# A selective-scan kernel on one Trainium2 core: the seed ahead of the exponentials, and semaphores per PSUM bank

## Chip, core and metric

The kernel runs on one core of a Trainium2 chip. The metric is device time in microseconds from the first to the last instruction as the runtime sees it; lower is better.

## What is computed

Two layers on images of 256 channels. Layer 0 is window attention with routing, followed by an MLP; layer 1 is a convolution followed by a selective scan over all 56 x 56 pixels of each of 8 images. The change lies in the scan of layer 1 alone:

```python
dt = softplus(dt_raw @ w_dt + dt_bias)
A = -exp(A_log)
def step(h, inp):
    xt, dtt, Bt, Ct = inp
    dA = exp(dtt[:, :, None] * A)
    h = dA * h + (dtt * xt)[:, :, None] * Bt[:, None, :]
    y = einsum('bdn,bn->bd', h, Ct)
    return h, y
```

There are 512 channels d and 64 states n for each; the state h is carried from one pixel to the next.

## The kernel before

The program runs in five phases one after the other: projections, routing, attention and MLP, the scan, and the output projection. `phase_scan` takes the images row by row: 56 rows of tokens (`y`). A row is cut into 16 units (`u`), one for each group of 32 channels, and a unit into 8 steps (`j`): four stretches of 14 pixels times two halves, each half with two pairs of images. A step thus has two scans, one for each pair (`i`), and there are 7168 steps in all. Two images share the 128 partitions, 64 states each.

Each engine has its own instruction stream, written out in the order of steps; a semaphore's count tells the others how far it is. In slot j:

- TensorE (`outer`, line 1605) multiplies x and B into `wB_ps`, a PSUM tile of two buffers (`j % 2`) with two banks each, one bank for each pair. Four matmuls, two for each bank. Before them it waits until `scanned` says that both scans of step j - 2 are over, since they read the same buffer. Then it computes the arguments of the exponentials of the next unit (`spread`, line 1618, two matmuls into the two buffers of `dt_ps`, each after the exponentials that read the buffer before), in odd slots contracts earlier states with C (`contract`, line 1631), and does one piece of work for the row two ahead (`row_steps`): in 36 of the 128 slots of a row this is a tap of the convolution (line 1650), nine in a run of 16 slots, so that units 0, 2, 4 and 6 have one in every slot and units 1, 3 and 5 one at their head.
- ScalarE computes four exponentials for the next unit (`decay`, line 1740; a fill is two of them, so there are two fills in a slot, `FPJ` = 2), copies a contraction out of PSUM in even slots (`take_fan`, line 1752), and writes the seed of step j (`seed`, line 1730): the state at the end of the step two before, put in front of each channel's 14 products in `wB_ps`, so that the scan starts from it. For j = 0 and 1 the state comes from `carry`. The seed waits for the products of its step (`wB_ready`). It stands between the two fills of the slot. The first fill of a unit also waits until all scans of the unit before the current one are over, since they read the buffer of `dA` that it writes. ScalarE's row work (gelu, softplus in pieces, copies) is at the end of the slot.
- VectorE runs the two scans (`scan`, line 1543), after `seeded` and `wB_ready`. A scan reads decays from `dA` and products with seeds from one bank of `wB_ps` and writes the states `hs`, a ring of four.
- GpSimd keeps the last states of a row (`keep_carry`, line 1392), masks and folds the contractions, and does part of the row work.
- SP issues all loads and stores, among them `load_x` (line 1284) for the next unit and `load_bc` for the next row.

`scanned` and `wB_ready` count one for each step: `scan` increments after its second scan, `outer` after its fourth matmul. In the last two rows there is no row two ahead, and so no row work on any engine.

## Time and profile before

| | us |
|---|---|
| median of 3 runs | 27324.6 (27315.9 to 27339.3) |
| profiled execution, its own time | 27305.2 |
| its span, first to last instruction | 27303.4 |
| VectorE busy | 20056.7 (73%) |
| TensorE matmul busy | 21728.1 (80%) |
| ScalarE busy | 17230.1 (63%) |
| GpSimd busy | 9824.9 (36%) |

The profile is one execution. Busy time is the union of an engine's instructions; the span of a matmul includes its passage through the array, so that matmuls overlap each other and a busy TensorE can still be short of its peak. Idle time is counted in front of the instruction that ended it, with what released that instruction. A timeline merges neighbouring instructions of one line into one row, `x4` for four of them. A window's columns are its length in us, then the busy us (and instructions) of TensorE's matmuls, of its weight loads, of VectorE, ScalarE and GpSimd, then TensorE's granted clock as a share of full speed, the DMA share and GB/s.

### The profile page before, as it was taken

To read this page: it belongs to the slowest core of one execution; us is meant where nothing else is said; L and a number is where in the kernel's file an instruction comes from. 1 tells how busy PE (TensorE), PEld (TensorE's weight loads), DVE (VectorE), ACT (ScalarE), POOL (GpSimd) and SP (SyncE) were. 2 spreads that over 40 slices of the span, in tenths; PEclk is the share of its full clock that TensorE was granted. 3 is DMA by queue.
4 is the path that set the end of the run, shared out by engine and by line. 5 is a ranking of instruction groups with operands and counts; after the bars stand their busy time and mean duration, and the time that the engine had idled before them with its cause. 6 is when DMAs were issued, how large, how long until landed. Compare 5 with 4: busy or idle time off the path is not lost. (4 is left out here: it accounts for less than half of the span.)

```text
span 27303.4 us, 548101 instructions
## 1 busy us (share of the span) xinstructions
PE 21728.1 (80%) x140484; PEld 11632.0 (43%) x140484; DVE 20056.7 (73%) x24099; ACT 17230.1 (63%) x48102; POOL 9824.9 (36%) x22607
## 2 busy tenths in 40 slices
PE   8777777775888888888888888888888888887555
PEld 5455555552444444444444444444444444443333
DVE  4566666664888888888888888888888888889222
ACT  3344444344777777777777777777777777777111
POOL 0000000003444444444444444444444444444111
PEclk9888888887999999999999999999999999999777
DMA  4322222222222222222222222222222222221222
GB/s 150 98 74 72 72 74 73 72 69 56 50 51 50 51 53 51 51 53 51 50 53 51 51 53 51 51 51 51 51 52 51 51 51 51 51 51 26 77 75 74
DMA packets 4199800, 1634.23 MB, mean 60 GB/s; under 512 B 3415553, under 2 KB 3942530, under 8 KB 4196499
## 3 DMA queue, kind: packets, MB, share of 16 engines
q1 hardware_dynamic: 4196499, 1596.75, 24.7%
q8 instruction: 1275, 20.89, 0.3%
q14 instruction: 2026, 16.60, 0.2%
HBM read 1084.70 MB, written 511.12 MB: 58 GB/s over the span
## 5 line engine op out<-in xcount | busy, mean ns | idle before, releaser
L1543 DVE TENSOR_TENSOR_SCAN s_hs<-s_dA,s_wB_ps 128x480 f32<-128x480 f32 x14336 | 15464.4, 1136 | 3131.9 <-ACT s_wB_ps L1730 2701.1
L1740 ACT ACTIVATE s_dA<-s_dt_ps,s_A_sb 128x224 f32<-128x224 f32 x28672 | 11432.0, 463 | 4223.8 <-PE s_dt_ps L1618 2941.1
L1605 PE MATMUL s_wB_ps<-s_x_diag,s_b_rows 126*128 126x224 bf16 x28672 | 6955.3, 400 | 1968.3 <-DVE s_hs L1543 1818.6
L1605 PEld LDWEIGHTS s_wB_ps<-s_x_diag,s_b_rows 126*128 126x128 bf16 x28672 | 3107.3, 122 | 6140.0 <-DVE s_hs L1543 4578.0
L1618 PE MATMUL s_dt_ps<-s_dt_rows,s_pick 72*128 72x448 bf16 x14336 | 4589.4, 385 | 1005.0 <-ACT s_dA L1740 993.9
L1401 POOL TENSOR_TENSOR s_own<-s_fan,s_mask 128x224 f32<-128x224 f32 x3584 | 2257.0, 630 | 8003.7 <-ACT s_fan L1752 7996.0
L1631 PE MATMUL s_fan_ps<-s_hs,s_c_cols 128*32 128x224 f32 x57344 | 3802.0, 382 | 2.6 <-DVE s_hs L1543 2.3
L1618 PEld LDWEIGHTS s_dt_ps<-s_dt_rows,s_pick 72*128 72x128 bf16 x14336 | 1874.7, 131 | 2760.8 <-ACT s_dA L1740 2080.7
L1631 PEld LDWEIGHTS s_fan_ps<-s_hs,s_c_cols 128*32 128x32 f32 x57344 | 1690.7, 111 | 1474.0 <-issue 1045.5
L942 ACT ACTIVATE b_probs<-b_scores,b_neg_max 128x256 f32<-128x256 f32 x1568 | 722.0, 473 | 2053.4 <-DVE b_neg_max L699 2053.4
L1650 PE MATMUL s_row_ps<-s_x_halo,s_conv_diag 128*128 128x440 f32 (+1 forms) x4032 | 1941.0, 566 | 74.4 <-DMA s_conv_diag<-CD 74.4
L687 DVE SCALAR_TENSOR_TENSOR b_lepe<-b_v_halo,b_lepe_k,b_lepe 128x432 f32<-128x432 f32 (+2 forms) x2688 | 1607.7, 668 | 0.0
L1730 ACT ACTIVATE s_wB_ps<-s_hs 128x64 f32<-128x64 f32 x5376 | 1564.5, 291 | 10.1 <-PE s_wB_ps L1605 10.1
L1405 POOL TENSOR_TENSOR s_three<-s_own 128x96 f32<-128x96 f32 x3584 | 1318.9, 368 | 280.8
L1752 ACT ACTIVATE s_fan<-s_fan_ps 128x224 f32<-128x224 f32 x3584 | 1342.9, 375 | 3.6 <-PE s_fan_ps L1631 3.6
L696 DVE TENSOR_REDUCE b_row_max<-b_scores 128x4 f32<-128x1024 f32 x392 | 478.7, 1221 | 1015.2 <-PE b_scores L796 1014.5
L661 POOL TENSOR_TENSOR b_rstd<-b_var_eps,b_half 112x4 f32<-112x4 f32 x56 | 57.0, 1019 | 3205.9 <-DVE b_var_eps L98 3205.9
L796 PE MATMUL b_scores<-b_k_sel,b_q_blk 128*128 128x256 f32 x3136 | 927.7, 445 | 320.9 <-DMA b_k_sel<-KT 212.2
L1413 POOL TENSOR_TENSOR s_two<-s_three,s_own 128x32 f32<-128x32 f32 x3584 | 1049.5, 293 | 0.0
L1417 POOL TENSOR_TENSOR s_y_sb<-s_two 128x32 f32<-128x32 f32 x3584 | 903.7, 252 | 315.4 <-POOL s_two L1413 67.3
L860 PE MATMUL b_tail_ps<-b_w_sb,b_hid 128*112 128x256 f32 x3584 | 875.7, 401 | 98.5 <-ACT b_hid L969 98.5
L1650 PEld LDWEIGHTS s_row_ps<-s_x_halo,s_conv_diag 128*128 128x128 f32 x4032 | 707.9, 193 | 547.6 <-issue 376.5
(190 smaller groups left out, 21779.0 us busy)
## 6 DMA issues: line engine op xcount, KB each, us to landing
s_x_diag<-XR SPq DMA_DIRECT2D x6272, 36.0 KB
s_x_halo<-XI SPq DMA_DIRECT2D x224, 672.0 KB, 4.4
s_conv_diag<-CD SPq DMA_DIRECT2D x224, 576.0 KB, 5.5
b_k_sel<-KT SPq DMA_DIRECT2D x1568, 64.0 KB, 1.8
b_v_sel<-VN SPq DMA_DIRECT2D x1568, 64.0 KB, 2.2
DTR<-s_dts SPq DMA_DIRECT2D x1344, 56.0 KB, 3.7
XR<-s_xs SPq DMA_DIRECT2D x2352, 32.0 KB, 1.9
s_dt_rows<-DTR SPq DMA_DIRECT2D x896, 84.0 KB
```

What stands on the lines that cost most here:

```text
L687: step = nc.vector.scalar_tensor_tensor(grid, src, tap, grid, ALU.mult, ALU.add)
L1401: nc.gpsimd.tensor_tensor(own[:, :, :], fan[st % 2][:, :, :], mask[:, :].rearrange("p (d t) -> p d t", d=1).broadcast_to([P, GD, TAU]), AL ...
L1405: nc.gpsimd.tensor_tensor(three[:, :, :], own[:, :, 0:3], own[:, :, 3:6], ALU.add).then_inc(folded, 1)
L1413: nc.gpsimd.tensor_tensor(two[:, 1, :], three[:, :, 2], own[:, :, 6], ALU.add).then_inc(folded, 1)
L1543: last = nc.vector.tensor_tensor_scan(hs[:, j % RING, i, :, :].rearrange("p d t -> p (d t)"), dA[u % 2][:, st, HP * half + i, :, :].rearra ...
L1605: last = nc.tensor.matmul(by_time[:, 1 + TAU * g:1 + TAU * g + TAU, :], b_rows[v][:, (NG * st + g) * PAIRS_B + p, :], x_diag[u % 2][:, :, ...
L1618: nc.tensor.matmul(dt_ps[:, f % 2, 0:T].rearrange("p (d n) -> p d n", d=2), pick[:, 2 * f // QD, :], dt_rows[v][:, d:d + 2, :], start=True ...
L1631: last = nc.tensor.matmul(fan_ps[32 * p:32 * p + 32, 0:GD * TAU], c_cols[v][:, NST * p + st, g, :, :].rearrange("k h t -> k (h t)"), hs[:, ...
L1650: step = nc.tensor.matmul(row_ps[:, 0:T].rearrange("p (b w) -> p b w", w=W)[:, :, lo:hi], conv_diag[:, CK * ky + kx, :], x_halo[:, ky, :, ...
L1730: nc.scalar.activation(start, state, ACT.Copy).then_inc(seeded, 1)
L1740: step = nc.scalar.activation(dA[u % 2][:, :, :, d, 1:SL].rearrange("n s p t -> n p s t"), dt_ps[:, f % 2, i * T // 2:(i + 1) * T // 2].re ...
L1752: nc.scalar.activation(fan[st % 2][:, :, :].rearrange("p d t -> p (d t)"), fan_ps[:, 0:GD * TAU], ACT.Copy).then_inc(fan_taken, 1)
```

## The change

The seed of step j now stands at the head of ScalarE's slot, in front of both fills, where it stood between them. `scanned` and `wB_ready` count one for each bank, two for each step: each scan increments, and the second matmul of each bank. TensorE waits in front of each bank's two matmuls for the scan of that bank alone, two steps earlier. The others wait for the same steps as before with doubled counts; SP's two waits on `wB_ready` now count `seeded`.

```diff
 def load_bc(y, v):
-    wait(sp, wB_ready, TILES * (y - 1) + 1 if ... else 0)
+    wait(sp, seeded, TILES * (y - 1) + 1 if ... else 0)
 # SP, row_of_tokens, before load_x
-                        wait(sp, wB_ready, NJ * unit)
+                        wait(sp, seeded, NJ * unit)
 def keep_carry(y, u, half):
-                pool.wait_ge(scanned, NJ * (NDG * y + u) + j + 1)
+                pool.wait_ge(scanned, 2 * NJ * (NDG * y + u) + 2 * j + 2)
 def scan(y, u, j):
-                dve.wait_ge(wB_ready, K + 1)
+                dve.wait_ge(wB_ready, 2 * K + 2)
...
                 for i in range(HP):
-                    last = nc.vector.tensor_tensor_scan(
+                    nc.vector.tensor_tensor_scan(
                         hs[:, j % RING, i, :, :].rearrange("p d t -> p (d t)"),
                         dA[u % 2][:, st, HP * half + i, :, :].rearrange("p d t -> p (d t)"),
-                        wB_ps[:, j % 2, i, 0:GD * SL], 0.0, ALU.mult, ALU.add)
-                last.then_inc(scanned, 1)
+                        wB_ps[:, j % 2, i, 0:GD * SL], 0.0, ALU.mult, ALU.add).then_inc(scanned, 1)
 def outer(y, v, u, j):
-                wait(pe, scanned, K - 1)
                 for i in range(HP):
+                    wait(pe, scanned, 2 * K + i - 3)
...
-                last.then_inc(wB_ready, 1)
+                    last.then_inc(wB_ready, 1)
 def contract(y, v, u, st):
-                pe.wait_ge(scanned, 2 * q + 2)
+                pe.wait_ge(scanned, 4 * q + 4)
 def seed(y, u, j):
-                act.wait_ge(wB_ready, K + 1)
+                act.wait_ge(wB_ready, 2 * K + 2)
 def decay(unit, u, first, last):
-                        wait(act, scanned, NJ * (unit - 1))
+                        wait(act, scanned, 2 * NJ * (unit - 1))
 # ScalarE, row_of_tokens
-                        if u + 1 < NDG or more:
-                            decay(NDG * y + u + 1, (u + 1) % NDG, FPJ * j, FPJ * j + 1)
                         seed(y, u, j)
                         if u + 1 < NDG or more:
-                            decay(NDG * y + u + 1, (u + 1) % NDG, FPJ * j + 1, FPJ * j + FPJ)
+                            decay(NDG * y + u + 1, (u + 1) % NDG, FPJ * j, FPJ * j + FPJ)
```

On ScalarE, at the end of a unit (steps j = 7 and j = 0 of the next), before; the write of `s_wB_ps` is the seed, the writes of `s_dA` are the exponentials:

```order
L1730 ACTIVATE s_wB_ps<-s_hs 128x2x32 [waits s_wB_ready]
L1735 REGISTER_ALU
L1740 ACTIVATE s_dA<-s_dt_ps,s_A_sb 128x4x4x14 [waits s_dt_spread]
L1740 ACTIVATE s_dA<-s_dt_ps,s_A_sb 128x4x4x14
L1735 ISA
L67 REGISTER_ALU [waits s_dt_spread]
L1740 ACTIVATE s_dA<-s_dt_ps,s_A_sb 128x4x4x14 [waits s_scanned]
L1740 ACTIVATE s_dA<-s_dt_ps,s_A_sb 128x4x4x14
L1723 REGISTER_ALU
L67 ISA [waits s_wB_ready]
L1730 ACTIVATE s_wB_ps<-s_carry 128x2x32 [waits s_carried]
```

The same place in the changed kernel (line numbers there are one lower):

```order
L1739 ACTIVATE s_dA<-s_dt_ps,s_A_sb 128x4x4x14 [waits s_dt_spread]
L1739 ACTIVATE s_dA<-s_dt_ps,s_A_sb 128x4x4x14
L1722 ISA
L67 ISA [waits s_wB_ready]
L1729 ACTIVATE s_wB_ps<-s_carry 128x2x32 [waits s_carried]
L1734 ISA
L1739 ACTIVATE s_dA<-s_dt_ps,s_A_sb 128x4x4x14 [waits s_scanned,s_dt_spread]
L1739 ACTIVATE s_dA<-s_dt_ps,s_A_sb 128x4x4x14
L1734 REGISTER_ALU
L1739 ACTIVATE s_dA<-s_dt_ps,s_A_sb 128x4x4x14 [waits s_dt_spread]
```

The seed of step 0 has moved in front of the exponentials that wait for `s_scanned`.

On TensorE, one plain slot before; `s_wB_ps` are the outer products, `s_dt_ps` the spread:

```order
L67 REGISTER_ALU
L1605 MATMUL s_wB_ps<-s_x_diag,s_b_rows 128x7x32 [waits s_scanned]
L1605 MATMUL s_wB_ps<-s_x_diag,s_b_rows 128x7x32 x3
L67 REGISTER_ALU
L1618 MATMUL s_dt_ps<-s_dt_rows,s_pick 128x448 [waits s_dA_ready]
```

And in the changed kernel:

```order
L67 ISA
L1604 MATMUL s_wB_ps<-s_x_diag,s_b_rows 128x7x32 [waits s_scanned]
L1604 MATMUL s_wB_ps<-s_x_diag,s_b_rows 128x7x32
L67 REGISTER_ALU
L1604 MATMUL s_wB_ps<-s_x_diag,s_b_rows 128x7x32 [waits s_scanned]
L1604 MATMUL s_wB_ps<-s_x_diag,s_b_rows 128x7x32
L67 REGISTER_ALU
L1617 MATMUL s_dt_ps<-s_dt_rows,s_pick 128x448 [waits s_dA_ready]
```

The third matmul of the step has a wait of its own, and a register instruction in front of it.

On VectorE, one step before (the scans are named SCALAR_TENSOR_TENSOR here):

```order
L1537 REGISTER_ALU
L1543 SCALAR_TENSOR_TENSOR s_hs<-s_dA,s_wB_ps 128x480 [waits s_fanned,s_wB_ready,s_seeded]
L1543 SCALAR_TENSOR_TENSOR s_hs<-s_dA,s_wB_ps 128x480
```

And in the changed kernel:

```order
L1537 REGISTER_ALU
L1538 ISA [waits s_seeded]
L1543 SCALAR_TENSOR_TENSOR s_hs<-s_dA,s_wB_ps 128x480 [waits s_fanned,s_wB_ready]
L1543 SCALAR_TENSOR_TENSOR s_hs<-s_dA,s_wB_ps 128x480
```

One instruction for the sequencer has come in front of each step's scans.

## Rows read from the trace of the kernel before

**Rows 1.** The page's groups: busy us, mean ns | idle before, releaser.

```profile
L1543 DVE TENSOR_TENSOR_SCAN s_hs<-s_dA,s_wB_ps 128x480 f32<-128x480 f32 x14336 | 15464.4, 1136 | 3131.9 <-ACT s_wB_ps L1730 2701.1
L1605 PE MATMUL s_wB_ps<-s_x_diag,s_b_rows 126*128 126x224 bf16 x28672 | 6955.3, 400 | 1968.3 <-DVE s_hs L1543 1818.6
L1605 PEld LDWEIGHTS s_wB_ps<-s_x_diag,s_b_rows 126*128 126x128 bf16 x28672 | 3107.3, 122 | 6140.0 <-DVE s_hs L1543 4578.0
```

**Rows 2.** Waits over the span: us in total, times, longest us.

```profile
DVE s_hs L1543 <- ACT s_wB_ps L1730: 2701.1, 2907, 19.8
...
DVE s_hs L1543 <- PE s_wB_ps L1605: 375.5, 349, 1.4
```

**Rows 3.** Windows: plain unit, tap unit, units 7-15, whole row, last row but one.

```profile
14954.52:14973.35 18.83, 15.51 (x117) 7.27 (x114) 17.15 (x16) 14.65 (x46) 7.62 (x22) 1.00 0.29 93
14973.35:14993.69 20.34, 19.88 (x128) 10.49 (x128) 17.15 (x16) 14.04 (x45) 7.62 (x22) 1.00 0.18 33
15072.02:15266.10 194.08, 154.46 (x1057) 72.50 (x1054) 158.35 (x150) 159.03 (x447) 109.50 (x243) 0.95 0.21 44
14934.24:15266.10 331.86, 280.91 (x1912) 136.52 (x1910) 278.38 (x262) 259.21 (x758) 162.82 (x397) 0.97 0.24 52
24656.57:24956.97 300.40, 236.61 (x1793) 112.08 (x1792) 275.01 (x257) 225.91 (x705) 123.31 (x356) 0.99 0.15 30
```

**Rows 4.** Timeline of a plain unit: start, us, instructions, idle before.

```profile
15002.68 4.29 DVE L1543 TENSOR_TENSOR_SCAN s_hs<-s_dA,s_wB_ps 128x480 f32<-128x480 f32 x4 [0.20 <-ACT s_wB_ps L1730]
...
15004.93 0.93 PE L1605 MATMUL s_wB_ps<-s_x_diag,s_b_rows 126*128 126x224 bf16 x4
...
15005.66 0.58 PE L1618 MATMUL s_dt_ps<-s_dt_rows,s_pick 72*128 72x448 bf16 x2
15006.09 0.79 ACT L1740 ACTIVATE s_dA<-s_dt_ps,s_A_sb 128x224 f32<-128x224 f32 x2 [0.72 <-PE s_dt_ps L1618]
15006.77 0.28 ACT L1730 ACTIVATE s_wB_ps<-s_hs 128x64 f32<-128x64 f32 x1
15006.97 0.79 ACT L1740 ACTIVATE s_dA<-s_dt_ps,s_A_sb 128x224 f32<-128x224 f32 x2
...
15007.17 4.29 DVE L1543 TENSOR_TENSOR_SCAN s_hs<-s_dA,s_wB_ps 128x480 f32<-128x480 f32 x4 [0.20 <-ACT s_wB_ps L1730]
```

**Rows 5.** Timeline where a unit begins (its first scan at 15012.52).

```profile
15011.49 0.79 ACT L1740 ACTIVATE s_dA<-s_dt_ps,s_A_sb 128x224 f32<-128x224 f32 x2 [1.63 <-DVE s_hs L1543]
...
15012.17 0.23 ACT L1730 ACTIVATE s_wB_ps<-s_carry 128x64 f32<-128x64 f32 x1
...
15012.52 2.20 DVE L1543 TENSOR_TENSOR_SCAN s_hs<-s_dA,s_wB_ps 128x480 f32<-128x480 f32 x2 [1.07 <-PE s_wB_ps L1605]
```

**Rows 6.** Timeline of TensorE over two slots of a tap unit.

```profile
15015.28 0.92 PE L1605 MATMUL s_wB_ps<-s_x_diag,s_b_rows 126*128 126x224 bf16 x4
15016.00 0.58 PE L1618 MATMUL s_dt_ps<-s_dt_rows,s_pick 72*128 72x448 bf16 x2
...
15017.17 0.92 PE L1605 MATMUL s_wB_ps<-s_x_diag,s_b_rows 126*128 126x224 bf16 x4
...
15020.28 0.35 PE L1605 MATMUL s_wB_ps<-s_x_diag,s_b_rows 126*128 126x224 bf16 x1
```

**Rows 7.** Timeline around a logarithm on ScalarE (two table loads).

```profile
15133.76 1.28 ACT L1806 ACT_TABLE_LOAD   x1
...
15135.65 1.28 ACT L1740 ACT_TABLE_LOAD   x1
...
15137.98 1.15 DVE L1543 TENSOR_TENSOR_SCAN s_hs<-s_dA,s_wB_ps 128x480 f32<-128x480 f32 x1 [2.72 <-ACT s_wB_ps L1730]
```

**Rows 8.** Timeline after the gelu: the scan, and TensorE's products behind it.

```profile
15082.66 4.29 DVE L1543 TENSOR_TENSOR_SCAN s_hs<-s_dA,s_wB_ps 128x480 f32<-128x480 f32 x4 [3.94 <-ACT s_wB_ps L1730]
...
15085.15 1.68 PE L1605 MATMUL s_wB_ps<-s_x_diag,s_b_rows 126*128 126x224 bf16 x4
```

**Rows 9.** Window after the gelu; PEclk 0.50 is the granted clock.

```profile
15084.00:15087.00 3.00, 3.00 (x8) 1.06 (x6) 2.95 (x3) 1.14 (x5) 1.48 (x4) 0.50 0.00 0
```

More of the change, by code:

```diff
@@ L1264, in load_bc @@
                 wait(sp, b_stored, 32 * NSP * NSP * (y + 1))
-                wait(sp, wB_ready, TILES * (y - 1) + 1 if not isinstance(y, int) or y > 0 else 0)
+                wait(sp, seeded, TILES * (y - 1) + 1 if not isinstance(y, int) or y > 0 else 0)
                 for x in range(TAU):
```

## The prediction

> **What bounds the kernel now.** I read the waits of the whole span first. The scan on VectorE runs 14336 times, is busy 15464 us and stands idle 3132 us before it [rows 1]; 2701 us of that ended when ScalarE had written a seed, 376 us when TensorE had [rows 2]. The diff touches no other phase, so this idle time is all that there is to win.
>
> Then I read stretches of a plain unit in order of time [rows 4]. One step is two scans. Four scans without a gap take 4.29 us, and the overlap of two neighbours is 0.08, so a step costs 2.11 us when VectorE never waits, and a unit of eight steps 16.9. The trace shows 18.83 for a plain unit [rows 3]. Every second step waits 0.20, and the reader can walk the ring that makes it: a scan of the earlier step ends at 15004.82 (two of the four from 15002.68), the outer products start at 15004.93 (0.11 later) and end 0.93 later, the spread starts behind them, the exponentials run at 15006.09, the seed only at 15006.77, and the scan two steps on starts at 15007.17. That is 2.35 us from the end of one scan to the start of the scan two steps later, where 2.11 are free. The seed's operands were there at 15005.86; it stood 0.9 us behind a spread and two exponentials that it doesn't need.
>
> At the end of each unit it is worse [rows 5]: the first exponentials of a slot 0 may only start when the last scan of the unit before has ended (15011.49, after 1.63 us of idle time), the seed of that step is behind them, and VectorE waits 1.07.
>
> Third, the units with a convolution tap in every slot, 20.34 us [rows 3]. There TensorE's starts are back to back [rows 6]: a slot without contraction takes 1.89 us (15015.28 to 15017.17), one with it 3.11 (to 15020.28), 5.00 for two steps against 4.22 on VectorE. TensorE is the bound there, not the seed.
>
> Fourth, units 7 to 15, where ScalarE also does the gelu, the logarithms and the copies of the row two ahead [rows 3]: a logarithm with its two table loads takes 3.1 us and leaves VectorE 2.72 idle [rows 7]; the gelu leaves 3.94 [rows 8].
>
> **The change, part by part.** *The seed ahead of the exponentials.* It adds and removes no ScalarE work: one seed and four exponentials per slot in either order. The wait it is now the first to meet (both banks' products) ends before the wait it passes (the spread), since TensorE issues the spread behind the outer products. So the engine never waits for the seed where it could have computed exponentials; these start later by the seed's own issue, 0.20 us (15006.77 to 15006.97 [rows 4]), and nobody waits for that unless TensorE's next spread is at the door. *The semaphores per bank.* TensorE may fill bank 0 while bank 1 is still being scanned, so only two of the four outer products lie behind the scan's end: four end after 0.93 and one takes 0.40 [rows 1, 4], so they start 0.18 apart and two end after 0.58. The new ring is 0.11 + 0.58 + 0.07 (a product's end to ScalarE's start, an estimate from the distance between spread and exponentials) + 0.28 for the seed + 0.12 to the scan = 1.16 us. Against 2.11 it leaves 0.95 us of slack: in plain steps VectorE is the bound.
>
> *Slot 0.* The seed is done before the last scan ends, so the 1.07 go. The exponentials still wait for that scan; they release the next two spreads about 0.9 and 1.55 us after it, TensorE's contraction follows, and the outer products of slot 2 come at 3.8, their seed at 4.15, against 4.22 when VectorE wants it. I charge 0.1 per unit: 17.0.
>
> *New waits.* TensorE now waits a second time inside each step, VectorE has one more sequencer instruction before the scans and one more increment. Behind TensorE's wait stand the other bank's products, the spread, the contraction and the tap; before the change all of them stood behind the same moment, the end of both scans, so none can start later, only the issue itself can cost. SP's loads for the next unit wait for a count of seeds instead of products, at most half a microsecond later; today the products' idle time was ended by the scan in 1819 of 1968 us [rows 1], so the loads are not late, and a unit of 17 us leaves them time. For VectorE the row says that two scans of different steps, with a wait between them, follow as closely as two of one step (four in 4.29), so I take nothing. For TensorE the price lies between nothing, since spreads with a wait of their own follow the products without a gap in [rows 6], and 0.11 + 0.122 us (from a scan's end to the first product, and one weight load [rows 1]) if the second pair's load can't be fetched ahead. I take nothing, as [rows 6] is the same engine in the same state, and keep 0.232 as the end of the range.
>
> *The sum, row of tokens by row.* There are 56; 54 carry work for a later row, the last two (300.4 us [rows 3] and about the same) consist of plain units.
> Plain units 1, 3, 5: 18.83 - 17.0 = 1.8; three of them 5.4 us a row.
> Tap units 0, 2, 4, 6: TensorE stays the bound at 4 x 5.00 less a little for two spreads that no longer wait, 19.9 for 20.34: 0.45, four of them 1.8.
> Units 7 to 15: 194.1 us now [rows 3]. Nine floors of 16.9 are 152.1, so 42.0 above. The plain ring is 9 x 1.95 = 17.5 of it and goes, but for 0.9 at slots 0. The other 24.5 are the long ScalarE blocks and what follows them. Such a block now meets a seed that has 0.95 us to spare: one gelu and four logarithms lose 4.7, leaving 19.8. Against that I set 2.0 for nine slots with 448-column products, in which TensorE will bind as in the tap units. 152.1 + 0.9 + 19.8 + 2.0 = 175: saves 19.1. The block after the gelu also runs TensorE at the granted clock 0.50, its lower level, after it stood idle [rows 9]; its four products took 1.68 instead of 0.93 [rows 8]. That idle time stays, since the exponentials are still behind the gelu, and so I leave this cost in.
> A row saves 26.3 of 331.9 us; 54 rows 1420. Two plain rows, 16 x 1.75 each: 55. Together 1475 us of the 3132.
> 27305 (the profiled execution) - 1475 = 25830. The median of the runs is 19 us above the profiled one: 25850.
>
> **The rivals.**
> 1. *VectorE pays for its longer head.* One more sequencer instruction per step, exposed at the size of the tail overlap, 0.08: 7168 x 0.08 = 570 us, 26420. Against it: today's steps with a wait in front are not slower than those within a step. Chance 0.09.
> 2. *The long blocks keep all of their cost* and ScalarE's in-order queue hands the saving on: units 7 to 15 save 8 instead of 19; 54 x 11 = 600 us less, 26450. For it: ScalarE is busy 159.0 of 194.1 us there [rows 3], more than VectorE's 158.4. Against: five of nine units have no block. Chance 0.08.
> 3. *TensorE isn't the bound in the tap units* and they too fall to 17.0: 4 x 2.9 x 54 = 630 us more, 25220. The row speaks for saturation: starts back to back [rows 6], 19.88 of 20.34 us busy [rows 3]. The Trainium skill, page Perfetto Trace Analysis, section Identifying the Most-Contended Engine, says that matmul busy time is no measure of TensorE's headroom and that the share of weight loads is to be read. By that rule (10.49 of 20.34 us, half) there would be room, and this rival's time would follow. I go by the starts, which leave no room between instructions. Chance 0.08.
> 4. *Slower.* The second wait splits TensorE's stream: in every step the second pair's weight load and wait are exposed, 0.232 us, and TensorE becomes the bound everywhere. 7168 x 0.232 = 1663, more than the 1475 won: 27510. It decides from 1475 / 7168 = 0.206 us per step. Against: in plain units TensorE is busy 15.5 of 18.83 us [rows 3] and could hide most of it. Chance 0.03.
> 5. *The change does not do what it says*: the seed, though ahead, is released no earlier, because the products' second count comes as late as the one count did. Then 27325, no change. Against: the products end at 15005.86, 0.9 before the seed [rows 4]. Chance 0.02.
> 6. *More goes than I allow*, the blocks being absorbed almost whole by the slack, two thirds or more of the 3132 us: 25200 or below. Chance 0.04.
>
> **How the numbers follow.** The forecast, 25850, has 0.66; its own range, from the charges that I rounded (a few us a row either way), is 25450 to 26250. Rivals 1 and 2 lie just above that, and the range takes them in: 25400 to 26500. Outside are 3 to 6, 0.17, and a little of the forecast's own tail. A measurement tells 0.2% (55 us) from no change here. Faster 0.95, within 0.2% 0.02, slower 0.03.
>
> **What would show it.** Right: in the changed kernel's trace a plain unit takes 17.0 us with the scans back to back, the seed starts within about 0.8 us of the scan that it follows, ScalarE's exponentials wait where the seed waited, and the 1.07 at unit ends is gone; a tap unit stays near 19.9 with TensorE's starts unbroken; a logarithm leaves about 1.8 us where it left 2.72. Wrong: a gap between the two pairs of outer products while both banks are free (rival 4), scans further apart than 1.05 us with seed and products long done (rival 1), tap units well under 19.5 (rival 3), or gaps of 2.7 at the logarithms still (rival 2). I would be wrong most of all if a fourth engine, the DMA queue or GpSimd, which folds and splits at the pace of the steps, were late now; at present neither is named among the waits of the scan.

## The result, and the profile after

The changed kernel takes 26215.55 us (median of 4 runs, 26190.47 to 26227.6), the kernel before, on the same chip, 27320.23 us (4 runs, 27293.78 to 27339.34). The ratio is 0.9595, with a 95% interval from 0.9578 to 0.9612: 1105 us less, where 1475 had been forecast. The sign and the range held; a quarter of the expected gain did not come.

The page of the kernel after, groups (busy us, mean ns | idle before, releaser); the first three answer to [rows 1], the last two are ScalarE's seed and TensorE's spread:

```profile
L1543 DVE TENSOR_TENSOR_SCAN s_hs<-s_dA,s_wB_ps 128x480 f32<-128x480 f32 x14336 | 15363.6, 1134 | 2136.8 <-ACT s_wB_ps L1729 1988.2
...
L1729 ACT ACTIVATE s_wB_ps<-s_hs 128x64 f32<-128x64 f32 x5376 | 1610.3, 300 | 2010.2 <-PE s_wB_ps L1604 2003.2
...
L1617 PE MATMUL s_dt_ps<-s_dt_rows,s_pick 72*128 72x448 bf16 x14336 | 4656.7, 382 | 1419.7 <-ACT s_dA L1739 1382.8
```

The waits of the kernel after over the span (us in total, times, longest):

```profile
ACT s_wB_ps L1729 <- PE s_wB_ps L1604: 2658.9, 2514, 5.4
...
DVE s_hs L1543 <- ACT s_wB_ps L1729: 1988.2, 2152, 18.7
...
PE s_dt_ps L1617 <- ACT s_dA L1739: 1382.8, 2471, 3.3
```

The scan's idle time fell from 3132 us [rows 1] to 2137, by 995. Its own busy time fell by another 101, mostly since scans that follow one another without a wait overlap. ScalarE now waits at the seed, 2659 us, where it used to come late to it: this is the reversal that the change makes. The seed's group on the page of the kernel before, with hardly any wait in front of it:

```profile
L1730 ACT ACTIVATE s_wB_ps<-s_hs 128x64 f32<-128x64 f32 x5376 | 1564.5, 291 | 10.1 <-PE s_wB_ps L1605 10.1
```

The next reading is by stretch. The windows of the kernel after in one row of tokens, the same stretches as the first four of [rows 3] (plain unit, tap unit, units 7 to 15, whole row; columns as there):

```profile
14489.10:14505.90 16.80, 15.74 (x118) 7.26 (x116) 16.77 (x17) 14.22 (x45) 7.25 (x21) 1.00 0.34 107
14505.90:14525.90 20.00, 19.35 (x127) 9.94 (x126) 17.20 (x17) 14.29 (x45) 7.92 (x23) 1.00 0.18 32
14599.50:14782.90 183.40, 154.38 (x1054) 68.57 (x1052) 157.36 (x149) 157.75 (x446) 108.64 (x242) 0.94 0.22 46
14468.70:14782.90 314.20, 280.04 (x1909) 130.64 (x1907) 276.53 (x261) 257.64 (x757) 161.75 (x396) 0.97 0.25 55
```

A single row varies by some us. So the table takes the mean of 48 rows of tokens (the third to the fiftieth), worked out from the starts of the scans in each trace, and sets the forecast of each stretch beside it:

| stretch | before, us | after, us | saved | forecast |
|---|---|---|---|---|
| a plain unit (1, 3, 5) | 18.83 | 16.76 | 2.07 | 1.8 |
| a tap unit (2, 4, 6) | 20.34 | 20.06 | 0.28 | 0.45 |
| unit 0 | 20.86 | 20.55 | 0.31 | 0.45 |
| units 7 to 15 together | 197.0 | 185.2 | 11.8 | 19.1 |
| a row | 335.4 | 316.2 | 19.2 | 26.3 |

54 rows of 19.2 and the last two rows (300.4 and 295.9 us before, 270.8 and 269.2 after) make 1093 us, for the 1105 between the medians and the 1083 between the two profiled executions. The miss has one place: units 7 to 15, 7.3 us a row, 394 us in all. The other terms together came out slightly better than forecast, so that 370 are missing in the sum.

A stretch of the plain unit in the kernel after, in order of time (start, us, instructions, idle before), to be read against [rows 4]:

```profile
14491.25 7.39 DVE L1543 TENSOR_TENSOR_SCAN s_hs<-s_dA,s_wB_ps 128x480 f32<-128x480 f32 x7
...
14495.66 0.93 PE L1604 MATMUL s_wB_ps<-s_x_diag,s_b_rows 126*128 126x224 bf16 x4
14496.39 0.58 PE L1617 MATMUL s_dt_ps<-s_dt_rows,s_pick 72*128 72x448 bf16 x2
14496.63 0.28 ACT L1729 ACTIVATE s_wB_ps<-s_hs 128x64 f32<-128x64 f32 x1 [0.50 <-PE s_wB_ps L1604]
14496.81 0.54 PE L1604 MATMUL s_wB_ps<-s_x_diag,s_b_rows 126*128 126x224 bf16 x2
14496.84 1.45 ACT L1739 ACTIVATE s_dA<-s_dt_ps,s_A_sb 128x224 f32<-128x224 f32 x4
14497.65 0.55 PE L1604 MATMUL s_wB_ps<-s_x_diag,s_b_rows 126*128 126x224 bf16 x2 [0.30 <-DVE s_hs L1543]
```

Seven scans stand in one piece, 7.39 us, where pieces of four were cut by a wait of 0.20. The seed (14496.63) starts 0.04 us after the products of its step (14495.66 + 0.93), and it is ScalarE that has waited 0.50 for them. The four exponentials follow in one piece. The last two lines show the second part of the change at work: TensorE fills one bank, waits 0.30 for the scan of the other, and fills that.

### The profile page after: what moved, and what is told of

Same layout as the page of the kernel before. It is cut to its first block and busy times, and to the rows that moved or that the text cites. A ratio compares the mean times of both kernels' runs of the same rounds, so it can differ in the third digit from the quotient of the medians.

```text
span 26220.1 us, 558917 instructions
## 1 busy us (share of the span) xinstructions
PE 21673.7 (83%) x140484; PEld 11326.4 (43%) x140484; DVE 19955.9 (76%) x24099; ACT 17154.8 (65%) x48102; POOL 9789.3 (37%) x22607
## 5 line engine op out<-in xcount | busy, mean ns | idle before, releaser
L1739 ACT ACTIVATE s_dA<-s_dt_ps,s_A_sb 128x224 f32<-128x224 f32 x28672 | 10571.2, 470 | 479.6 <-DVE s_hs L1543 451.5
L1604 PE MATMUL s_wB_ps<-s_x_diag,s_b_rows 126*128 126x224 bf16 x28672 | 7142.7, 395 | 503.0 <-DVE s_hs L1543 423.0
L1617 PE MATMUL s_dt_ps<-s_dt_rows,s_pick 72*128 72x448 bf16 x14336 | 4656.7, 382 | 1419.7 <-ACT s_dA L1739 1382.8
L1604 PEld LDWEIGHTS s_wB_ps<-s_x_diag,s_b_rows 126*128 126x128 bf16 x28672 | 2883.6, 115 | 4588.5 <-DVE s_hs L1543 2244.9
L1617 PEld LDWEIGHTS s_dt_ps<-s_dt_rows,s_pick 72*128 72x128 bf16 x14336 | 1804.7, 126 | 3525.4 <-ACT s_dA L1739 2896.7
L1751 ACT ACTIVATE s_fan<-s_fan_ps 128x224 f32<-128x224 f32 x3584 | 1366.2, 381 | 4.7 <-PE s_fan_ps L1630 4.7
```

Source lines behind the costliest of these rows:

```text
L1604: last = nc.tensor.matmul(by_time[:, 1 + TAU * g:1 + TAU * g + TAU, :], b_rows[v][:, (NG * st + g) * PAIRS_B + p, :], x_diag[u % 2][:, :, ...
L1617: nc.tensor.matmul(dt_ps[:, f % 2, 0:T].rearrange("p (d n) -> p d n", d=2), pick[:, 2 * f // QD, :], dt_rows[v][:, d:d + 2, :], start=True ...
L1739: step = nc.scalar.activation(dA[u % 2][:, :, :, d, 1:SL].rearrange("n s p t -> n p s t"), dt_ps[:, f % 2, i * T // 2:(i + 1) * T // 2].re ...
L1751: nc.scalar.activation(fan[st % 2][:, :, :].rearrange("p d t -> p (d t)"), fan_ps[:, 0:GD * TAU], ACT.Copy).then_inc(fan_taken, 1)
```

## The experiments

All ratios are to the kernel before, run beside each experiment on the same chip.

**Each part of the change alone.** The first experiment has only the new place of the seed, with the semaphores as before; the second only the semaphores per bank, with the seed between the exponentials as before.

```
# e1_order, against the kernel before
-                        if u + 1 < NDG or more:
-                            decay(NDG * y + u + 1, (u + 1) % NDG, FPJ * j, FPJ * j + 1)
                         seed(y, u, j)
                         if u + 1 < NDG or more:
-                            decay(NDG * y + u + 1, (u + 1) % NDG, FPJ * j + 1, FPJ * j + FPJ)
+                            decay(NDG * y + u + 1, (u + 1) % NDG, FPJ * j, FPJ * j + FPJ)
# e2_banks: the rest of the change, without these lines
```

> The kernel before with the seed moved to the head of ScalarE's slot and nothing else; the semaphores count steps as before. Theory: it is the order on ScalarE that wins, since even with all four products behind the scan's end the ring is 0.11 + 0.93 + 0.07 + 0.28 + 0.12 = 1.51 us, under the 2.1 of a step; 26200 to 26320 us. Rival: the split by bank carries half of the gain or more, then 26700 or above.

> The changed kernel with the seed back between the two fills, so that the semaphores per bank alone remain. Theory: the ring gets 0.35 shorter (2.35 to 2.0), which takes the 0.20 out of plain steps but leaves the wait at the head of a unit (1.07 to about 0.7) and the long blocks: 1.1 us a unit or less, 26500 to 26900 us. Rival: the banks alone give nothing, 27250 to 27350; or they give all of it, 26200.

Measured: the order alone 26157.18 us, 0.9598 [0.9582, 0.9614]; the semaphores alone 27106.58 us, 0.9948 [0.9931, 0.9964]. The order brings the whole gain. Its scan group and its plain unit, tap unit and units 7 to 15 are those of the full change:

```profile
L1543 DVE TENSOR_TENSOR_SCAN s_hs<-s_dA,s_wB_ps 128x480 f32<-128x480 f32 x14336 | 15340.8, 1134 | 2136.9 <-ACT s_wB_ps L1730 2093.1
```

```profile
14475.20:14492.00 16.80, 15.12 (x116) 7.46 (x114) 16.77 (x17) 14.48 (x45) 7.22 (x21) 1.00 0.32 104
14492.00:14511.90 19.90, 19.58 (x128) 10.18 (x128) 17.09 (x17) 14.21 (x45) 7.91 (x23) 1.00 0.17 33
14585.30:14769.10 183.80, 157.27 (x1054) 72.66 (x1052) 157.55 (x150) 157.82 (x446) 108.28 (x242) 0.92 0.21 46
```

The semaphores alone give a plain unit of 18.3 us (below): the wait of 0.20 in every second step is gone, but the wait at the unit's head grows from 1.07 to 1.22 (mean of the 48 rows), since the seed of slot 0 still stands behind exponentials that wait for the last scan. I had expected 26500 to 26900 us of them, and that expectation is missed.

```profile
14866.60:14884.90 18.30, 15.83 (x115) 6.14 (x114) 17.07 (x17) 14.64 (x46) 7.60 (x22) 1.00 0.28 92
```

**Where the rest went: first test, flawed.** In the kernel after, a logarithm costs the scan not one wait but three (shown below). My theory: the exponentials behind it come late, TensorE's spread waits for them, and the contraction and the products of the step after are queued behind the spread. To take the spread out of their way I put it last in its slot:

```
# e3_spread_last, against the kernel after (TensorE, one slot)
                         outer(y, v, u, j)
-                        if u + 1 < NDG or more:
-                            spread(...)
                         ... contract(...)
                         if ahead:
                             row_steps(y + 2, NJ * u + j)
+                        if u + 1 < NDG or more:
+                            spread(...)
```

> The changed kernel with TensorE's spread moved to the end of its slot, behind the contraction and the row work. Theory: in units 7 to 15 the saving that was forecast went into a new wait, TensorE's spread for exponentials that a long ScalarE block made late, with the contraction and the next products queued behind it; with the contraction ahead of it about 1.8 us come back at each of four logarithms a row (390 us) and a little at the heads of tap units: 25700 to 25900 us. Rival: ScalarE's own occupancy is the bound there, the order on TensorE changes nothing: 26150 to 26280, or it is slower, since the exponentials start later in every odd slot, above 26300.

Measured 29218.03 us, 1.0722 [1.0704, 1.074]: slower by far. The waits say why, and it is not what was to be tested:

```profile
DVE s_hs L1543 <- ACT s_wB_ps L1729: 4199.2, 3378, 18.0
PE s_fan_ps L1630 <- ACT s_fan L1751: 4099.0, 3466, 4.1
```

The contraction's bank is single, and ScalarE empties it (take_fan, L1751) behind the exponentials; these now came later, so the contraction waited 4099 us for the bank, a wait that the kernel after does not have. The rival had named the outcome, slower because the exponentials start later. The test made a second ring and says nothing on the first.

**The same test with the bank emptied early.** One kernel puts take_fan between the seed and the exponentials and changes nothing else; the other has that and the contraction ahead of the spread.

```
# e6a_fan_early, against the kernel after (ScalarE, one slot)
                         seed(y, u, j)
-                        if u + 1 < NDG or more:
-                            decay(...)
                         ... take_fan(...)
+                        if u + 1 < NDG or more:
+                            decay(...)
# e6_contract_first: the same, and on TensorE
                         outer(y, v, u, j)
-                        if u + 1 < NDG or more:
-                            spread(...)
                         ... contract(...)
+                        if u + 1 < NDG or more:
+                            spread(...)
```

> The changed kernel with ScalarE's copy of the contraction (take_fan) between the seed and the exponentials instead of behind them; TensorE as in the changed kernel. It is the base for the next run. Its operands are there when the seed's are, so it waits for nothing; the exponentials of even slots start about 0.3 us later. Both theories: 26150 to 26330 us.

> As the run before, and TensorE's contraction stands ahead of the spread in its slot, the row work behind it. Theory: after a long ScalarE block TensorE's spread waits for late exponentials, and the contraction and the products of two steps on are queued behind it; with the contraction done during that wait the products come 1.0 to 1.7 us earlier (its length at the higher and the lower clock), four to five times in 54 rows: 25800 to 26000 us. Rival: after a block ScalarE's own queue decides, whatever TensorE does: 26150 to 26330; spreads that come later in odd slots could then make it slower still.

Measured 26379.58 us, 0.9666 [0.965, 0.9682] for the base, a little slower than expected, and 26097.7 us, 0.9559 [0.9543, 0.9575] with the contraction first: 282 us less for the one edit under test. The time lies between the two intervals, 98 us above the theory's, so the sum doesn't decide; the waits behind the logarithms do. First, a logarithm in the kernel after, in order of time:

```profile
14659.40 1.28 ACT L1805 ACT_TABLE_LOAD   x1
...
14661.17 0.21 ACT L1729 ACTIVATE s_wB_ps<-s_carry 128x64 f32<-128x64 f32 x1
14661.40 1.28 ACT L1739 ACT_TABLE_LOAD   x1
14661.61 2.20 DVE L1543 TENSOR_TENSOR_SCAN s_hs<-s_dA,s_wB_ps 128x480 f32<-128x480 f32 x2 [1.22 <-ACT s_wB_ps L1729]
14662.70 1.47 ACT L1739 ACTIVATE s_dA<-s_dt_ps,s_A_sb 128x224 f32<-128x224 f32 x4
...
14663.54 0.36 PE L1617 MATMUL s_dt_ps<-s_dt_rows,s_pick 72*128 72x448 bf16 x1 [2.54 <-ACT s_dA L1739]
...
14664.71 1.72 PE L1630 MATMUL s_fan_ps<-s_hs,s_c_cols 128*32 128x224 f32 x16
14664.73 2.20 DVE L1543 TENSOR_TENSOR_SCAN s_hs<-s_dA,s_wB_ps 128x480 f32<-128x480 f32 x2 [0.92 <-ACT s_wB_ps L1729]
...
14666.36 1.52 PE L1604 MATMUL s_wB_ps<-s_x_diag,s_b_rows 126*128 126x224 bf16 x4
...
14668.85 3.24 DVE L1543 TENSOR_TENSOR_SCAN s_hs<-s_dA,s_wB_ps 128x480 f32<-128x480 f32 x3 [1.92 <-PE s_wB_ps L1604]
```

The scan waits 1.22, 0.92 and 1.92, together 4.06 us. The seed slips out ahead of the second table load (14661.17), as hoped. But the exponentials behind that load end TensorE's wait of 2.54, then come contraction and products, both at a long duration, and the third of these waits ends only behind them. With the contraction ahead of the spread, the same place reads:

```profile
14616.04 2.20 DVE L1543 TENSOR_TENSOR_SCAN s_hs<-s_dA,s_wB_ps 128x480 f32<-128x480 f32 x2 [1.22 <-ACT s_wB_ps L1729]
...
14616.23 1.00 PE L1630 MATMUL s_fan_ps<-s_hs,s_c_cols 128*32 128x224 f32 x16 [0.81 <-ACT s_fan L1751]
...
14619.12 0.92 PE L1604 MATMUL s_wB_ps<-s_x_diag,s_b_rows 126*128 126x224 bf16 x4
14619.18 5.33 DVE L1543 TENSOR_TENSOR_SCAN s_hs<-s_dA,s_wB_ps 128x480 f32<-128x480 f32 x5 [0.94 <-ACT s_wB_ps L1729]
```

The contraction runs while the table is loaded, and the wait of 1.92 is gone: five scans stand in one piece. It is so at all four logarithms: in the mean of the 48 rows this third wait is 1.29 to 2.11 us in the base and 0.01 to 0.08 with the contraction first, 6.9 us a row less. That is the place and the size of the theory. The whole 282 us are not the same thing, as the means of these rows show (us; the last run is described below):

| stretch | kernel after | e6a_fan_early | e6_contract_first | e9_spread_where_needed |
|---|---|---|---|---|
| a plain unit (1, 3, 5) | 16.76 | 16.82 | 17.60 | 16.82 |
| a tap unit (2, 4, 6) | 20.06 | 20.36 | 19.26 | 19.26 |
| units 7 to 15 together | 185.2 | 186.7 | 184.1 | 181.1 |
| a row | 316.2 | 319.1 | 314.7 | 309.3 |

The contraction first has a price elsewhere: in slot 1 of the plain units, where nothing is late, the spread now comes behind a contraction, and a plain unit takes 17.6 us. New waits of this kind, 0.4 to 0.9 us each, also stand in units 7 to 15, so that these save only 2.6 us a row net. The tap units, which have no logarithm, gain 1.1 each, which the theory had not counted.

**A rival: it is ScalarE's queue that makes the later scans wait.** If so, it must help to write two seeds in a row behind each of the five long blocks, so that the second doesn't stand behind the late exponentials.

```
# e7_two_seeds, against the kernel after (ScalarE; BLOCKS are the slots of the gelu and the logarithms)
-                        seed(y, u, j)
+                        s = NJ * u + j
+                        if not ahead or s - 2 not in BLOCKS:
+                            seed(y, u, j)
+                        if ahead and s - 1 in BLOCKS:
+                            seed(y, u, j + 1)
# e8_both: the same edit on e6_contract_first
```

> The changed kernel, in which ScalarE writes the seeds of two steps one after the other in the slot behind each of the five long blocks (gelu and four logarithms), ahead of that slot's exponentials; TensorE as in the changed kernel. Theory (the products behind the spread are late): the gap at the second seed, 0.9 us, goes, but the next one grows by as much, since its products still wait behind the spread: 26180 to 26280 us. Rival (ScalarE's queue decides): five times 0.9 in 54 rows come back: 25930 to 26020.

> Contraction ahead of the spread, take_fan ahead of the exponentials, and two seeds behind the long blocks. Theory: with the products no longer behind the contraction the earlier seed is worth something: 50 to 250 us under the run with the contraction first alone. Rival: nothing beyond what the two seeds bring alone.

Measured 26276.6 us, 0.9625 [0.9609, 0.9641], and 26171.83 us, 0.9592 [0.9576, 0.9608]: no gain in the first, and 74 us more than without the second seed in the second, where I had expected less; that one is a miss. The rows of e7_two_seeds at the same logarithm:

```profile
14705.10 0.45 ACT L1730 ACTIVATE s_wB_ps<-s_carry 128x64 f32<-128x64 f32 x2
14705.53 4.29 DVE L1544 TENSOR_TENSOR_SCAN s_hs<-s_dA,s_wB_ps 128x480 f32<-128x480 f32 x4 [1.22 <-ACT s_wB_ps L1730]
...
14713.01 1.15 DVE L1544 TENSOR_TENSOR_SCAN s_hs<-s_dA,s_wB_ps 128x480 f32<-128x480 f32 x1 [3.19 <-PE s_wB_ps L1605]
```

The middle wait (0.92) is gone, four scans stand in one piece, and the last wait has grown from 1.92 to 3.19. What was saved at one step is waited out at the next: not the seed but the products decide when the scans of the third step start. At each of the four logarithms, in all of the 48 rows, the seed of that step waits for the products, 2.0 to 2.2 us in the mean. The rival falls. In e8_both it is the same exchange: the second wait behind a logarithm, 0.94 to 1.01 us in e6_contract_first, goes, and the third, 0.01 to 0.08 there, comes back as 1.15 to 1.33.

**What the blocks cost in each kernel.** In both kernels the gelu and the four logarithms become a copy of the same shape, so that ScalarE loads no table in the scan; the results are then others. The copies take about as long as the functions did (1.72 us for the gelu's 1.70, 0.65 to 0.69 for a logarithm's 0.58), so what goes is the ten table loads of a row, 1.28 us each.

```
-                    nc.scalar.activation(flat, flat, ACT.Gelu_apprx_tanh).then_inc(row_act, 1)
+                    nc.scalar.activation(flat, flat, ACT.Identity).then_inc(row_act, 1)
...
-                    nc.scalar.activation(lg[:, :], ex[:, :], ACT.Ln, bias=1.0).then_inc(row_act, 1)
+                    nc.scalar.activation(lg[:, :], ex[:, :], ACT.Identity).then_inc(row_act, 1)
```

> The changed kernel without the long blocks of ScalarE: the gelu and the four logarithms of the row two ahead are replaced by a copy of the same shape (an identity activation, so no table is loaded); the values of the gate and of the step sizes are therefore others, the rest of the program is the same. Theory (the saving that failed to come in units 7 to 15 is held back by the blocks, each of which starts the chain exponentials late, spread late, products late): units 7 to 15 fall from 185 us to 162 or less, and the kernel to 24,800 to 24,950 us. Rival (TensorE or another engine bounds units 7 to 15 anyhow): they stay above 172 us and the kernel above 25,400.

> The kernel before with the same replacement (gelu and four logarithms are a copy of the same shape). Theory: without the blocks the change is worth what its other terms say, about 1.95 us a plain step pair's unit in units 7 to 15 too, so this kernel takes 1,250 to 1,350 us more than the changed one without blocks: 26,100 to 26,250. Rival (the blocks keep nothing back): the difference is the 1,105 us that was measured with blocks, or less.

Measured 25300.12 us, 0.9268 [0.9253, 0.9282], and 26299.74 us, 0.9637 [0.9622, 0.9652]: a difference of 1000 us. The theory is missed in both: the changed kernel takes some 350 us more than it said, without reaching the rival's 25,400, and the difference is not 1,250 to 1,350 but what the rival of the second run said, 1,105 or less. Means of the same 48 rows: units 7 to 15 take 178.7 us in the kernel before without table loads and 168.6 in the changed one. So the loads cost 197.0 - 178.7 = 18.3 us a row before, and 185.2 - 168.6 = 16.6 after. Even this small difference is blurred: in the changed kernel without loads a wait appears that the kernel before without loads has once in its whole span and the other runs not at all, ScalarE's for a store of the step sizes. A place in the timeline, and the waits over the span:

```profile
14259.41 0.58 ACT L1809 ACTIVATE s_dts<-s_dt 128x448 bf16<-128x448 f32 x1 [1.44 <-DMA DTR<-s_dts]
...
14260.36 4.29 DVE L1543 TENSOR_TENSOR_SCAN s_hs<-s_dA,s_wB_ps 128x480 f32<-128x480 f32 x4 [1.33 <-ACT s_wB_ps L1729]
```

```profile
ACT s_dts L1809 <- DMA DTR<-s_dts: 80.2, 48, 6.0
```

In the mean the scan loses 1.4 us a row at that step; without it the loads would cost about 18.0 after. They keep nearly all of their cost.

**The contraction first only where it pays.** The last kernel takes e6_contract_first and leaves the spread ahead in the eight slots in which that run had shown new waits, six of them a slot 1 (and in each slot 1 of the last two rows).

```
# e9_spread_where_needed, against e6_contract_first (TensorE, one slot)
                         outer(y, v, u, j)
+                        s = NJ * u + j
+                        early = s in (9, 25, 41, 57, 77, 89, 101, 113) if ahead else j == 1
+                        if early and (u + 1 < NDG or more):
+                            spread(...)
                         ... contract(...)
-                        if u + 1 < NDG or more:
+                        if not early and (u + 1 < NDG or more):
                             spread(...)
```

> The run with the contraction ahead of the spread, but in the eight slots in which that run showed new gaps (slot 1 of the units without tap, and two slots in units 9 and 12) the spread stays ahead. Theory (which of the two should stand first depends on which of their releases comes first: the exponentials are late only behind a block): the plain units go back from 17.6 to 16.8, the logarithm keeps its short gaps, and a row loses 5 to 6 us against that run: 25,750 to 25,850 us. Rival (the new gaps come from take_fan's new place on ScalarE, not from the contraction's): no change, 26,050 to 26,150.

Measured 25837.93 us, 0.9468 [0.9455, 0.9481], inside the theory's interval and the fastest kernel of this study that still computes the two layers: 0.9468 / 0.9595 = 0.987 of the changed kernel, each against its own runs of the kernel before. Its scan group, and its plain unit, tap unit, and units 7 to 15:

```profile
L1543 DVE TENSOR_TENSOR_SCAN s_hs<-s_dA,s_wB_ps 128x480 f32<-128x480 f32 x14336 | 15321.6, 1134 | 1811.2 <-ACT s_wB_ps L1733 1677.0
```

```profile
14319.30:14336.10 16.80, 15.66 (x115) 6.44 (x114) 16.78 (x16) 14.41 (x46) 7.20 (x21) 1.00 0.36 100
14336.10:14355.50 19.40, 19.40 (x130) 9.96 (x129) 17.17 (x18) 14.47 (x45) 7.89 (x23) 1.00 0.18 35
14427.80:14604.20 176.40, 152.80 (x1056) 63.33 (x1055) 156.76 (x150) 157.78 (x447) 108.47 (x242) 0.96 0.24 48
```

The plain unit is back at 16.8, and a row takes 5.4 us less than in e6_contract_first, as the theory said. Against the kernel after a row gains 6.9 us in the mean: 4.1 in units 7 to 15 (181.1 for 185.2; the row shown, 176.4 for 183.4, gains more than most) and the rest in unit 0, which takes 0.6 less, and the tap units, 0.8 each. In a tap unit TensorE was idle for 0.65 of the 20.00 us shown for the kernel after and is not idle in the 19.40 shown here: it works on the contraction while it used to wait for ScalarE between two spreads. In the last two rows the choice was a poor one: the last but one takes 272.9 us here and 267.4 in e6_contract_first.

## Why the prediction was right, and where it was wrong

**The ring of the plain step: right.** The prediction walked it from scan end to scan, 2.35 us, and said that with the seed at the head VectorE would bind. It does: 16.76 us for the 17.0 of the forecast. A step came out at 2.09 us instead of 2.11, and the 0.1 a unit charged at slot 0 was not needed. Two readings of the ring were a little off, without consequence: the scan taken to end at 15004.82 ends at 15004.88 in the trace, and since neighbours overlap, 2.01 us are free between the end of one scan and the start of the scan two steps later, not 2.11. Of the marks, three came out otherwise than set: the seed starts 0.96 us after the scan that it follows (mean of slots 2 to 7 of the plain units), not 0.8; ScalarE's waits moved to the seed, while its exponentials hardly wait any more; and the 1.07 at unit heads became nothing at the heads of the tap units 2, 4 and 6 but 0.67 at those of the units behind a tap unit.

**The part of the semaphores: right in effect, idle in cause.** The new ring was worked out as 1.16 us, with two products behind the scan's end instead of four. With all four (0.93 for 0.58) it is 1.51, still under the free time, so by the prediction's own numbers the second half of the change was worth nothing on top of the first; I did not draw that conclusion, and e1_order shows it. The same run (0.9598 beside 0.9595) and the pieces of seven scans in 7.39 us show that the doubled increments cost nothing that can be measured either: the prices of rivals 1 and 4 came out at nothing, as taken.

**Tap units: right.** TensorE stayed the bound, 20.06 us for 19.9. Rival 3, for which the Trainium skill (page Perfetto Trace Analysis, section Identifying the Most-Contended Engine) would have spoken through the low share of weight loads (one of the two measures that the section names), did not come: with weight loads at 9.94 of 20.00 us the unit moved by 0.28 only. The starts were the better measure here. They missed one thing: the room between the spreads, which the contraction fills in e9_spread_where_needed.

**Units 7 to 15: the step that failed.** The term was 19.1 us a row and measured 11.8. It had two parts. The first: a block "now meets a seed that has 0.95 us to spare", so that one gelu and four logarithms "lose 4.7". The mark that the prediction set was met and beaten at the logarithm shown, 1.22 us where it said 1.8 and [rows 7] has 2.72. But the reasoning stopped at that step. The kernel before has a second wait, one that I did not look for when I read [rows 7], two steps behind the 2.72 (timeline of the kernel before):

```profile
15143.55 4.38 DVE L1543 TENSOR_TENSOR_SCAN s_hs<-s_dA,s_wB_ps 128x480 f32<-128x480 f32 x4 [1.27 <-ACT s_wB_ps L1730]
```

2.72 + 1.27 is 3.99 us before, 1.22 + 0.92 + 1.92 is 4.06 after. From the first table load to the scan that ends the disturbance it is 9.79 us before (15133.76 in [rows 7] to 15143.55) and 9.45 after (14659.40 to 14668.85). In the mean of the 48 rows and four logarithms the two waits before sum to 4.08 us and the three after to 3.62. The chain in between, table load, exponentials, spread, contraction, products, is the same in both, and the seed stands only at its end. Moving the seed for the most part shares the same wait out over three steps. The prediction had the sentence that should have led there: the exponentials start later, "and nobody waits for that unless TensorE's next spread is at the door". After a block it is at the door. The spread's groups of the kernel before and of both kernels without table loads (before, then changed):

```profile
L1618 PE MATMUL s_dt_ps<-s_dt_rows,s_pick 72*128 72x448 bf16 x14336 | 4589.4, 385 | 1005.0 <-ACT s_dA L1740 993.9
L1618 PE MATMUL s_dt_ps<-s_dt_rows,s_pick 72*128 72x448 bf16 x14336 | 4400.3, 374 | 403.4 <-ACT s_dA L1740 393.6
L1617 PE MATMUL s_dt_ps<-s_dt_rows,s_pick 72*128 72x448 bf16 x14336 | 4557.5, 374 | 775.1 <-ACT s_dA L1739 737.2
```

The table loads bring 994 - 394 = 600 us of TensorE's waiting for exponentials before and 1383 - 737 = 646 after: the chain through the spread stood there before the change and was not shortened by it. (That the whole rose from 994 to 1383 comes mostly with the semaphores: e1_order, with the same gain, has 1048.) By the two runs without table loads the blocks lose 0.3 to 1.7 us a row instead of 4.7 (the copies keep the blocks' own time, and behind the gelu's copy the scan waits 1.09 us in the one and 1.04 in the other). Rival 2 had said that the blocks would keep their cost, and in that it was right; its cause, ScalarE's in-order queue, is refuted by e7_two_seeds as far as the seed goes. What that queue makes late are the exponentials, and TensorE's queue hands their delay on (e6_contract_first). The rival's sum was too low, since the other waits of these units did go.

The second part: the plain ring's share of these nine units, less 0.9 and 2.0, was to bring 14.6 us; without table loads it brought 10.2, or 11.6 but for the store. What holds the other 3.0 to 4.4 is argued only: in those units slots carry short work of the row ahead on ScalarE, TensorE and VectorE. In the trace of e4_after_noblk the scan of one row waits there for the seed 13 times, 7.3 us, for the products three times, 1.5 us, and for the contraction twice, 0.9 us. Which of these works is to blame was not tried.

That the time still lies in the forecast's own range, 34 us inside its upper end, is luck in part. The range allowed "a few us a row either way" for rounded charges; the miss was not a rounding but one term, 7.3 us a row.

## What to carry to other kernels

Two rings through the same in-order queues can hide one behind the other: when an operation is moved ahead in a queue, follow the operations that it passes as far as the next wait that they end, not only the one that moves. Price a disturbance by the whole time until the work runs in step again, not by the largest single wait, and look for the second wait already in the trace before the change. When two operations of one queue have releases that come in a different order from place to place, their order is best chosen by place, as e9_spread_where_needed shows.

## What the runs showed of the hardware

TensorE's clock makes a long wait dearer. Windows of the kernel after behind the logarithm shown above, the last three columns are the granted clock, the DMA share and GB/s:

```profile
14660.00:14663.00 3.00, 0.73 (x3) 0.11 (x2) 1.78 (x3) 2.96 (x5) 2.92 (x6) 1.00 0.15 43
14663.00:14666.00 3.00, 2.14 (x18) 0.80 (x18) 2.08 (x3) 2.92 (x10) 2.78 (x6) 0.70 0.13 39
14666.00:14669.00 3.00, 3.00 (x19) 1.48 (x11) 1.08 (x2) 1.08 (x4) 2.72 (x6) 0.73 0.33 65
```

After the wait of 2.54 us the granted clock is 0.70 and 0.73, a mean over time at its two levels (2.4 and 1.2 GHz); the contraction takes 1.72 us there and 1.02 in a plain unit, the products 1.52 and 0.93. In e9_spread_where_needed the contraction interrupts the same wait, TensorE idles 0.80 and 1.00 us, the granted clock stays at 1.00 and the contraction takes 1.00:

```profile
14489.68 1.00 PE L1630 MATMUL s_fan_ps<-s_hs,s_c_cols 128*32 128x224 f32 x16 [0.80 <-ACT s_fan L1755]
...
14491.69 0.36 PE L1617 MATMUL s_dt_ps<-s_dt_rows,s_pick 72*128 72x448 bf16 x1 [1.00 <-ACT s_dA L1743]
```

```profile
14490.00:14493.00 3.00, 1.68 (x21) 0.80 (x13) 2.06 (x3) 2.99 (x9) 2.92 (x6) 1.00 0.14 41
```

So 0.7 and 0.6 us of the chain behind a logarithm were the clock's. The other thing I had not expected is that a seed between the logarithm and the next exponentials needs no table load of its own: it ran 0.21 us at 14661.17, with the load of 1.28 us behind it, and the first wait fell by 1.5 us where the ring's slack had promised 0.95.
